# Second and third thirds of the gate weight scaled, split and turned ahead of the x pieces

### Which function is being tuned?

```python
def _L0_ffn_ref(x, w_gate, w_up, w_down):
    def act_qdq(x):                       # one scale for the whole tensor
        qmax = 2.0 ** 15 - 1.0
        scale = jnp.maximum(jnp.max(jnp.abs(x)) / qmax, 1e-12)
        return jnp.clip(jnp.round(x / scale), -qmax - 1.0, qmax) * scale
    def lpbq_dequant(w):                  # blocks of 32, 4 bits
        O, I = w.shape
        wb = w.reshape(O, I // 32, 32)
        s = jnp.maximum(jnp.max(jnp.abs(wb), axis=-1, keepdims=True) / 7.0, 1e-12)
        return (jnp.clip(jnp.round(wb / s), -8.0, 7.0) * s).reshape(O, I)
    x = act_qdq(x)
    up = act_qdq(x @ lpbq_dequant(w_up).T)
    gate = act_qdq(x @ lpbq_dequant(w_gate).T)
    sig = fixed_qdq_u16(jax.nn.sigmoid(gate))
    gate = act_qdq(gate * sig)
    o = act_qdq(gate * up)
    return o @ lpbq_dequant(w_down).T

x = x + tanh(g_xattn[0]) * _L0_xattn_ref(_layernorm(x), ctx_1024, ...)
x = x + tanh(g_ffn[0]) * _L0_ffn_ref(_layernorm(x), w_gate, w_up, w_down)
x = x + tanh(g_xattn[1]) * _L1_xattn_ref(ctx_1024, _layernorm(x), ...)
x = x + tanh(g_ffn[1]) * _L1_ffn_ref(_layernorm(x), ...)
```

### What does the change do?

VectorE scales the second third before it waits for the last reciprocal roots of x, and the third third right behind the reduction that gives the largest value, ahead of `scale_of`. TensorE turns the second third ahead of the first x piece and the third third ahead of the first product. ScalarE copies the second third ahead of the first x piece and the third third ahead of the first product's result. No operation is added or left out.

```diff
--- before.py
+++ after.py
@@ -673,9 +673,10 @@
                                                     ALU.mult, ALU.max, dst))
 
 
+            gate_weight_value(1)
             dve.wait_ge(a_rstd2, 4)
             nc.vector.tensor_tensor_reduce(amn[:], amc[:], rs[:], 1.0, 0.0, ALU.mult, ALU.max, pmax[:, 0:1]).then_inc(mx_part, 1)
-            gate_weight_value(1)
+            gate_weight_value(2)
             scale_of(sx[:, 0:1], 1, 7, 0, ones[:], 1.0 / QMAX)
             after()
             then(nc.vector.reciprocal(sx[:, 1:2], sx[:, 0:1]))
@@ -704,7 +705,6 @@
             weight_low(1, 0, 1, WG_BANK[0])
             x_low(0)
             x_low(1)
-            gate_weight_value(2)
             x_quant(2)
             x_quant(3)
 
@@ -1122,6 +1122,7 @@
                 nc.scalar.copy(wTh[:, 1, :, 256 * h:256 * h + 256], bank2(WG_BANK[h])).then_inc(w_hi, 1)
 
             gate_weight_high(0)
+            gate_weight_high(1)
 
             def x_high(b):
                 act.wait_ge(f_turned, b + 1)
@@ -1136,11 +1137,10 @@
 
             x_high(0)
             x_high(1)
-            gate_weight_high(1)
+            gate_weight_high(2)
             g_out(0, 0)
             x_high(2)
             x_high(3)
-            gate_weight_high(2)
             g_out(0, 1)
             for m in range(2, KF):
                 g_out(0, m)
@@ -1452,6 +1452,8 @@
             warm(2, 0)
             largest(1, 1, 0, 7)
             warm(3, 0)
+            pe.wait_ge(w_deq0, 2)
+            weight_turn(wg, 1, WG_BANK[1])
 
             def f_turn(b):
                 pe.wait_ge(f_q, TB * b + TB)
@@ -1479,8 +1481,8 @@
 
             f_turn(0)
             f_turn(1)
-            pe.wait_ge(w_deq0, 2)
-            weight_turn(wg, 1, WG_BANK[1])
+            pe.wait_ge(w_deq0, 3)
+            weight_turn(wg, 2, WG_BANK[2])
 
             for n, (w_, x_, waited, value) in enumerate(((wTh, xqh, f_hi, 2), (wTl, xqh, w_lo, 1), (wTh, xql, f_lo, 2))):
                 pe.wait_ge(waited, value)
@@ -1489,8 +1491,6 @@
                              skip_group_check=True)
             ins.then_inc(g_mm, 1)
             g_product(0, 1)
-            pe.wait_ge(w_deq0, 3)
-            weight_turn(wg, 2, WG_BANK[2])
             f_turn(2)
             f_turn(3)
             for m in range(2, KF):
```

### Where does the old version spend its time?

The page is one execution under the profiler, slowest core; times in us unless marked ns, Lnnn a source line. Parts: engine busy times, 40 slices in busy tenths (PEclk is TensorE's granted clock), DMA queues, the critical chain, the costliest instruction groups (busy, mean ns, idle before and its releaser), DMA issues.

```text
span 230.8 us, 3494 instructions; the slowest of 8 cores (224.9 to 230.8 us)
## 1 busy us (share of the span) xinstructions
PE 203.9 (88%) x1214; PEld 176.6 (76%) x1214; DVE 187.2 (81%) x400; ACT 140.3 (61%) x260; POOL 122.7 (53%) x136
## 2 busy tenths in 40 slices
PE   3889999797999999999997178998999689999994
PEld 3779689675788787888886077887988568899993
DVE  0489999869999757999999899678789458788765
ACT  2137859256578746999997799753453521076560
POOL 6167838200067003999992898182599500465551
PEclk9999997999999999999999869999999958999998
DMA  5897383000000004000008998000002300000001
GB/s 110 231 344 258 133 262 119 3 0 0 0 3 1 0 0 94 0 0 0 0 3 266 251 300 275 3 0 1 0 3 68 68 0 3 0 0 3 1 0 45
DMA packets 7248, 16.44 MB, mean 71 GB/s; under 512 B 2296, under 2 KB 4928, under 8 KB 6720
## 3 DMA queue, kind: packets, MB, share of 16 engines
q1 hardware_dynamic: 6384, 15.83, 23.2%
q10 hardware_dynamic: 848, 0.40, 0.7%
HBM read 15.18 MB, written 1.05 MB: 70 GB/s over the span
## 4 chain that ended last, share of the span: by engine, by line
PE 43%; DVE 30%; ACT 12%; DMA 7%; issue 6%; POOL 1%; DVEq 0%; SPq 0%; POOLq 0%
PE ps L1327 12%; PE ps L1340 5%; DVE gbuf L773 5%; PE ps L1363 5%; DVE amx L699 4%; DMA ubuf<-in_L_xattn_WT 4%; ACT ps L1227 3%; DVE amx L756 3%; PE ps L1599 2%; DVE sigbuf L767 2%; DMA skew<-gbuf 2%; PE ps L1785 2%; PE ps L1790 2%; PE ps L1786 2%; ACT sigbuf L1199 2%
## 5 line engine op out<-in xcount | busy, mean ns | idle before, releaser
L1340 PE MATMUL ps<-ones,ident 128*128 128x128 f32 x270 | 41.1, 308 | 15.0 <-DVE amx L819 6.8
L1340 PEld LDWEIGHTS ps<-ones,ident 128*128 128x128 f32 x270 | 37.8, 219 | 17.2 <-DVE amx L819 7.7
L1327 PE MATMUL ps<-xqh,wTh 128*128 128x512 f32 x94 | 37.5, 399 | 0.0
L1327 PE MATMUL ps<-xql,wTh 128*128 128x512 f32 x94 | 36.7, 390 | 0.0
L1327 PE MATMUL ps<-xqh,wTl 128*128 128x512 f32 x94 | 36.6, 389 | 0.0
L452 POOL TENSOR_SCALAR gbuf<-gbuf,sg 128x512 f32<-128x512 f32 x20 | 23.4, 1194 | 16.2 <-DVE gbuf L778 16.2
L1327 PEld LDWEIGHTS ps<-xql,wTh 128*128 128x128 f32 x94 | 17.6, 188 | 3.8
L1327 PEld LDWEIGHTS ps<-xqh,wTl 128*128 128x128 f32 x94 | 17.7, 188 | 3.4
L1327 PEld LDWEIGHTS ps<-xqh,wTh 128*128 128x128 f32 x94 | 17.7, 188 | 3.4
L1135 ACT COPY gbuf<-ps 128x512 f32<-128x512 f32 x24 | 14.0, 591 | 8.9 <-PE ps L1327 8.7
L699 DVE TENSOR_REDUCE amx<-gbuf 128x1 f32<-128x512 f32 x24 | 15.2, 679 | 4.4 <-ACT gbuf L1135 4.4
(11 more groups left out here) (340 smaller groups left out, 546.3 us busy)
## 6 DMA issues: line engine op xcount, KB each, us to landing
xwbuf<-in_L_ffn_ff_w SPq DMA_DIRECT2D x2, 2048.0 KB, 20.0
x<-in_x SPq DMA_DIRECT2D x4, 512.0 KB, 10.5
ubuf<-in_ctxT SPq DMA_DIRECT2D x2, 1024.0 KB, 14.3
xwbuf<-in_L_ffn_q_w SPq DMA_DIRECT2D x1, 1024.0 KB, 5.5
xwbuf<-in_L_ffn_o_w SPq DMA_DIRECT2D x1, 1024.0 KB, 10.0
gbuf<-in_L_ffn_w_gate SPq DMA_DIRECT2D x1, 768.0 KB, 16.6
ubuf<-in_L_ffn_w_up SPq DMA_DIRECT2D x1, 768.0 KB, 5.6
ubuf<-in_L_ffn_w_down SPq DMA_DIRECT2D x1, 768.0 KB, 7.4
```

What stands on the lines that cost most here:

```text
L1327: ins = mm(out_, w[w_], v[v_], start=start and n == 0, stop=stop and n == 2, skip_group_check=True)
L1340: mm(ps[:, bank_, 0:P], ident[:], ones[:], start=True, stop=True, skip_group_check=True)
```

### How fast was the old version?

| | |
|---|---|
| median of 3 runs | 231.49 us (230.67 to 233.18) |
| profiled execution, its own time | 232.58 us |
| span of its slowest core (core 5) | 230.8 us |
| spans of the eight cores | 224.9 to 230.8 us |
| TensorE / VectorE / ScalarE / GpSimd busy | 88% / 81% / 61% / 53% of the span |
| 43 to 48 us: TensorE / VectorE busy | 3.74 / 4.87 us of 5.00 |
| 48 to 52 us: TensorE / VectorE busy | 3.51 / 1.97 us of 4.00 |
| 52 to 56 us: TensorE / VectorE busy | 2.56 / 4.00 us of 4.00 |
| 60 to 68 us: TensorE / VectorE busy | 8.00 / 7.90 us of 8.00 |

### Faster or slower?

Faster: a run takes 0.91% less time than it did.

The changed kernel took 228.78 us (median of 18 runs, 227.47 to 230.50) against 230.83 us for the kernel before (median of 18 runs). The ratio is 0.9909 with a 95% interval of 0.9883 to 0.9935, so between 1.5 and 2.7 us less, 2.1 us in the middle.

A forecast was written before the change was run, and what follows sets the result against it. VectorE, without slack from 51.5 us, bounds the path, TensorE nearly full. 1.99 + 0.60 - 0.15 = 2.44 us, less about 0.1; 2.2 us taken for the slowest core: 231.49 - 2.2 = 229.3 us, range 228.4 to 231.0.

The forecast's parts named there:

- within 1%: Whole kernel: time within 1% of the kernel before, chance 0.53; faster by over 1% 0.43, slower by over 1% 0.04.
- the removed wait: VectorE before the third low part: its idle 1.99 us goes, as ScalarE's copy is done by about 47 us, not 51.4.
- the scaling moved into waiting time: VectorE between low parts and quantising of x: the third third's scaling (0.69 us) leaves, about 0.60 us of it unoverlapped.
- a later largest value: VectorE at the reciprocal roots: second third's scaling replaces a 0.47 us wait, so the largest value comes 0.13 to 0.15 us later.
- new waits: VectorE waiting for ScalarE's copies of x: about 0.1 us lost, taken off the 2.44 us sum.
- The two thirds: VectorE: second third's scaling replaces the 0.47 us root wait; the third's goes where the second's stood, under the largest-value wait.
- VectorE and TensorE come forward together: Up to the weight's low part: both engines gain the same, so that low part moves from 74.91 to 72.6 us.
- 1.93 us of idle time before the fifth x turn: TensorE before the fifth x turn: this idle time goes along with VectorE's wait, a 1.93 us term in TensorE's sum.
- The way to slower: Root and scaling slow each other, front copies and turns delay x pieces, about 1.5 us each way; 232.8 us, no separate chance.

### Why was the prediction right, and what it missed?

It forecast 229.3 us (228.4 to 231.0), 2.2 us under the kernel before, with "within 1%" as the likeliest outcome. Measured were 228.78 us, 2.1 us under the 230.83 us of the kernel before, and a ratio of 0.9909 (0.9883 to 0.9935). That the two gains agree so closely is partly luck: the stretch which the prediction reasoned about gained more than forecast, through the clock too, and the kernel as a whole gained less than the stretch. Both are told below.

**Main cause.** Before the change ScalarE copied the third third of the gate weight behind x copies 2 and 3. Those waited for TensorE turns which stood behind the second product. Core 5 before the change, ScalarE:

```profile
49.88 1.08 ACT L1128 CAST xqh<-ps 128x512 fp32r<-128x512 int16 x2 [1.16 <-PE ps L1462]
...
50.84 0.61 ACT L1122 CAST wTh<-ps 128x512 fp32r<-128x512 f32 x1
```

VectorE takes its work in order, so it stood still for 1.99 us at the third third's low part, and the next pieces' quantising and low parts, which stand behind it, began only at 52.1 us. With turn and copy ahead of the first product's result that wait is gone. When ScalarE's copy alone was put back behind the two x copies in the changed kernel, VectorE waited 2.16 us again and the kernel took 1.0009 of the time before (0.9977 to 1.0041), although scaling and turning stayed early.

**The sum.** The prediction added the removed wait (1.99 us) and the scaling moved into waiting time (0.60 us), took off 0.15 us for a later largest value and about 0.1 us for new waits, had 2.34 us, and took 2.2 us for the slowest core. From the end of GpSimd's last root to the low part of the next weight the cores took 32.8 us before and 30.3 us after, so the gain there was 2.48 us. Two small terms measured otherwise. The largest value came 0.06 us later, not 0.13 to 0.15 us: the scale's reduction started 1.02 us after the root before and 1.08 us after the change. VectorE did finish its own reduction 0.17 us later, as forecast, but two dummy products that TensorE runs behind the root covered most of that: it began to load the weights for turning the maxima 0.48 to 0.50 us after the root before and 0.54 to 0.56 us after the change. The new waits cost less than 0.1 us: from the scale's reduction to the low part core 5 took 31.80 us before and 29.25 us after, 2.55 us less, against 2.59 us for the two gains. The wait in front of the fifth x low part is 0.24 us in the chain, where a wait of 0.08 us stood before.

**The scaling is worth nothing by itself.** The prediction entered its 0.60 us as a saving of its own. With VectorE's order changed alone the wait for the copy grew from 1.99 to 2.58 us and the kernel took 1.0022 of the time before (0.9986 to 1.0059). The saving counts only once the copy is early.

**The two thirds.** The prediction put the second third's scaling into the wait for the roots, and the third's where the second's had stood, under the wait for the largest value. Both moves are needed for the third's to fit there: with the third third moved alone the scale of x came 1.48 us after the root, against 1.08 us with both, and the gain to the low part was 2.1 us. With the second third moved alone the low part stood at 32.84 to 32.90 us and nothing was gained: TensorE's wait for ScalarE's second x copy grew from 0.23 to 0.68 us.

**TensorE and the step that was missed.** The prediction said that VectorE and TensorE come forward together, and that held. It counted TensorE's 1.93 us of idle time before the fifth x turn as lost time only; the slowest core's profile shows a granted clock of 1.00 from 43 to 76 us. On four of the other cores the clock fell after that idle time: core 0 shows 0.57 and 0.58 from 54 to 58 us, after 0.64 us of work in the 2 us ahead, and its gate maxima were complete 12.94 us behind the low part, against 12.32 us on cores without the dip. In single microseconds the granted clock there is 0.50, half of full speed. The Trainium skill says in "TensorE: Matmul & The Clock Gate", Part 1, that a gate lets the array run at 1.2 or 2.4 GHz by how busy it has been, and that the moment of the change varies from run to run. The trace agrees: the clock goes between 1.00 and 0.50, and in the four kernels profiled that had the idle time (the kernel before and three variants that kept or restored it) four, one, five and six of eight cores show the dip, 16 of 32. With dummy products in that idle time and nothing else changed no core had the dip and all needed 12.3 us. The change removes it too, so the affected cores gained 3.1 us (32.81 + 12.94 before, 30.35 + 12.32 after), and the others 2.5 us.

**The way to slower.** It needed GpSimd's last root and VectorE's scaling to slow each other, and the x pieces to be held up. Neither happened: the scaling took 0.69 us beside the root and 0.69 us without it, the root 0.69 us in both kernels, and the first x turn began 1.53 us after the start of the scale's reduction, against 1.54 us before. The 232.8 us given for this way do not follow from its terms: 231.49 us and 1.5 us make 233.0 us, and twice 1.5 us more than that.

**What stays open.** From the last root to the complete gate maxima the eight cores gained 2.8 us in the mean, the whole kernel 2.1 us (1.5 to 2.7). The rest, behind the gate maxima, has the same median of 139.3 us in both profiles, but single cores need up to 143.7 us there, and the slowest core is in both profiles the one that does. The spans of many executions point the same way: a core took 227.3 us in the mean of 24 executions of the kernel before (those measured beside four of the variants) and 224.8 us in the mean of 18 executions of the changed one, 2.5 us less, while the slowest of the eight cores fell from 228.7 to 226.8 us, 1.9 us less. So roughly half a microsecond of the gain is lost in which core happens to be the slowest. The two means come from different series of measurements; what makes single cores long behind the gate maxima, and where the remaining 0.3 us went, was not settled. TensorE's turn of the third third put back by itself was not tried. The chains suggest what it is worth: its 0.44 us stood between the second product and the x turns before the change and are gone, and with ScalarE's copy alone put back the stretch to the low part stayed 0.4 us shorter than in the kernel before.

### What carries over to other kernels?

An engine works in order, so a short operation whose result is needed soon (here a copy of 0.6 us) must not stand behind operations that wait for a longer chain. Look for the longest wait in the engine that sets the end, name its releaser, and follow what stood in front of that releaser on its own engine; saving work ahead of such a wait only makes it longer (here 1.99 us became 2.58 us). Read the granted clock on all cores and not on the slowest alone: an idle time that seems harmless in one core's profile can cost clock in the next.

### What did the runs show of the hardware?

A TensorE idle time of 1.9 us was followed within the next microseconds by about 4 us in which the granted clock went down to 0.50, on 16 of 32 cores of programs that had it, and on none of 24 without it. Products of 128x512 whose records show 0.39 us at a clock of 1.00 showed 0.63 us in the dip (core 0 of the kernel before):

```profile
53.87 0.39 PE L1327 MATMUL ps<-xqh,wTl 128*128 128x512 f32 x1
...
54.79 0.63 PE L1327 MATMUL ps<-xqh,wTl 128*128 128x512 f32 x1
```

The dip cost 0.6 us at the gate maxima and nothing at the next weight's low part ahead of them (32.81 to 32.82 us from the last root on cores with it, 32.80 to 32.83 us on the others). VectorE set the pace up to there: it was busy for 15.9 of the 16 us from 60 to 76 us. In contrast, all eight cores stayed at a granted clock of 1.00 through the nearly gapless products from 60 us to 76 us in both kernels.
